# A routed-expert block on one core: the slot table in DRAM with the slots of a tile 1208 bytes apart

**Profile.** How to read it: one execution, slowest core, us unless ns; L and a number is a source line. 1 busy time by engine, 2 the same in 40 slices (tenths; PEclk the granted TensorE clock), 3 DMA queues, 4 the chain that set the end, 5 groups by cost and what they waited for, 6 DMA issues and landing times.

```text
span 333.3 us, 5188 instructions
## 1 busy us (share of the span) xinstructions
PE 282.7 (85%) x1316; PEld 204.9 (61%) x1316; DVE 190.7 (57%) x496; ACT 127.7 (38%) x239; POOL 196.7 (59%) x208
## 2 busy tenths in 40 slices
PE   3889899289957696998969797999999999999980
PEld 1244355045535575776747675788888888888860
DVE  2698878997897576686334342444544454445440
ACT  2679667124757331322321321333233323332320
POOL 5189988358885687355675635555646455644313
PEclk9999799655997597999999799999999999999996
DMA  7999999845974536666396447756857646866344
GB/s 219 339 388 325 308 337 350 326 130 95 163 142 108 141 113 33 97 96 83 77 95 74 86 64 102 155 82 116 139 109 127 110 83 94 157 111 103 47 59 63
DMA packets 27026, 48.69 MB, mean 146 GB/s; under 512 B 9524, under 2 KB 10296, under 8 KB 25976
## 3 DMA queue, kind: packets, MB, share of 16 engines
q0 software_dynamic: 9760, 20.49, 38.7%
q1 hardware_dynamic: 14408, 15.04, 15.3%
q10 hardware_dynamic: 2832, 12.85, 13.1%
HBM read 28.51 MB, written 19.85 MB: 145 GB/s over the span
## 4 chain that ended last, share of the span: by engine, by line
DMA 40%; issue 20%; DVE 12%; POOL 11%; PE 11%; ACT 2%; POOLq 2%; SPq 0%; ACTq 0%; DVEq 0%
DMA out<-rows,slot 32%; POOL rows L438 4%; DMA out<-rows 4%; POOL out L457 4%; POOL slot_table L425 3%; PE bank L902 3%; PE bank L895 2%; PE bank L917 2%; DVE w_lo L834 2%; DVE rows L695 2%; DMA rows<-in_x 2%; POOLq L449 1%; PE bank L934 1%; DMA slot_table<-entry,slot_index 1%; DVE w_hi L672 1%
## 5 line engine op out<-in xcount | busy, mean ns | idle before, releaser
L457 POOL DMA_INDIRECT out<-rows,slot x39 | 62.5, 1602 | 73.8 <-DMA out<-rows,slot 40.7
L986 PE MATMUL bank<-w_hi,xt_hi 128*128 x156 | 65.4, 419 | 0.9 <-issue 0.9
L813 DVE TENSOR_TENSOR xt_lo<-bank,xt_hi 128x512 fp32r<-128x512 f32 x39 | 27.0, 691 | 64.3 <-ACT xt_hi L581 54.7
L987 PE MATMUL bank<-w_lo,xt_hi 128*128 x156 | 61.7, 395 | 0.0
L988 PE MATMUL bank<-w_hi,xt_lo 128*128 x156 | 61.5, 394 | 0.0
L602 ACT ACTIVATE rows<-bank,slot 128x512 f32<-128x512 f32 x39 | 26.8, 688 | 63.1 <-PE bank L1015 29.8
L438 POOL DMA_INDIRECT rows<-xn_rows,slot x39 | 39.2, 1004 | 18.3 <-issue 11.8
L589 ACT ACTIVATE rows<-bank 128x256 f32<-128x256 f32 x39 | 15.0, 385 | 84.4 <-PE bank L988 76.7
L425 POOL DMA_INDIRECT slot_table<-entry,slot_index x32 | 33.5, 1047 | 17.7 <-DVE slot_index L776 8.9
L1013 PE MATMUL bank<-w_hi,gt_hi 128*128 x78 | 31.5, 404 | 10.3 <-DVE gt_lo L830 9.8
L819 DVE SCALAR_TENSOR_TENSOR rows<-rows,bank 128x256 f32<-128x256 f32 x39 | 16.3, 419 | 37.9 <-ACT rows L589 34.3
(11 more groups left out here) (128 smaller groups left out, 456.3 us busy)
## 6 DMA issues: line engine op xcount, KB each, us to landing
w_lo<-in_w ACTq DMA_DIRECT2D x8, 1024.0 KB, 7.4
xn_rows<-w_hi SPq DMA_DIRECT2D x17, 256.0 KB, 8.9
rows<-in_x SPq DMA_DIRECT2D x16, 256.0 KB, 4.5
out<-rows SPq DMA_DIRECT2D x16, 256.0 KB, 5.6
w_lo<-in_w ACTq DMA_DIRECT2D x8, 512.0 KB, 6.9
w_hi<-in_ctx_t SPq DMA_DIRECT2D x4, 256.0 KB, 5.5
slot<-slot_table SPq DMA_DIRECT2D x39, 1.0 KB, 1.7
rows<-xn_rows,slot POOLq DMA_INDIRECT x39
```

Of the source, the lines that this page charges most:

```text
L457: pool.indirect_dma_start(out=out[0:SPARE + P * READY[segment(i)], :], out_offset=bass.IndirectOffsetOnAxis(ap=slot[:, i, 0:1].bitcast(U32 ...
L813: dve.tensor_tensor(xt_lo[:, i % 2].rearrange("p k s -> p (k s)"), ps_x[i % 2][:], xt_hi[:, i % 2].rearrange("p k s -> p (k s)").bitcast(F32),
L986: pe.matmul(ps_h[i % 2][:], xt_hi[:, i % 2, k, :], hi, start=(k == 0), stop=False)
L987: pe.matmul(ps_h[i % 2][:], xt_hi[:, i % 2, k, :], lo, start=False, stop=False)
```

**Starting point.**

- Median of three runs: 338.5 us (337.24, 338.5, 344.83)
- The profiled execution: 335.28 us
- Its span: 333.3 us
- PE busy: 282.7 us, 85%
- POOL busy: 196.7 us, 59%
- DVE busy: 190.7 us, 57%
- ACT busy: 127.7 us, 38%
- Mean granted clock of PE: 0.925 of full speed

**Reference program.**

```python
x = x + tanh(g_xattn) * softmax(scores(ctx_512) * layernorm(x))      # 4 x 512 rows of 512
h = layernorm(x).reshape(-1, 512)                                   # 2048 tokens
routing = sigmoid(h @ Wg.T)                                         # 8 experts
_, top = top_k(routing + bias, 2)                                   # each token goes to 2 of them
w = take(routing, top); w = w / w.sum(-1, keepdims=True)
out = sum over the two experts e of  w_e * W2[e] @ (silu(W1[e] @ h) * (W3[e] @ h))
x = x + tanh(g_ffn) * out
```

**Patch.** Slot s now lies in row (s mod 128) * 151 + s div 128 of the same table, so that the 128 slots of one tile of the list are 151 rows, or 1208 bytes, apart, and neighbouring tiles of the list stand in neighbouring columns of 8 bytes. The regions of the experts, which were 16 KB apart, are now 16 columns, or 128 bytes, apart. DVE works out the row from the slot with three more operations for each group of tiles. `list_tiles` now counts columns where it counted rows, with as many operations as before. The tensor, the number and the size of the accesses, and the start-up write of the table stay as they are.

```diff
+        by_place = table[:].rearrange("(p i) c -> p i c", p=P)
...
-        WT = 8
+        WT = 11
...
-                row = sp.value_load(list_row[0:1, i:i + 1], min_val=0, max_val=ROWS - P)
-                sp.dma_start(slot[:, i, :], table[ds(row, P), :]).then_inc(s_slot_in[i % SLOT_SEMS], 16)
+                column = sp.value_load(list_row[0:1, i:i + 1], min_val=0, max_val=RPP - 1)
+                sp.dma_start(slot[:, i:i + 1, :], by_place[:, ds(column, 1), :]).then_inc(s_slot_in[i % SLOT_SEMS], 16)
...
-                dve.tensor_reduce(slot_index[:, g % 2, 0:n], parts[:, 0:n], AX_X, ALU.add).then_inc(s_slots, 1)
+                weight_step(g, 9, dve.tensor_reduce(slot_of[:, 0:n], parts[:, 0:n], AX_X, ALU.add))
+                weight_step(g, 10, dve.tensor_scalar(place[:, 0:n], slot_of[:, 0:n], P - 1, None, ALU.bitwise_and))
+                weight_step(g, 11, dve.scalar_tensor_tensor(out=by_tile[:, 0:n], in0=place[:, 0:n], scalar=float(P * RPP - 1),
+                                                            in1=slot_of[:, 0:n], op0=ALU.mult, op1=ALU.add))
+                dve.tensor_scalar(slot_index[:, g % 2, 0:n], by_tile[:, 0:n], 1.0 / P, None, ALU.mult).then_inc(s_slots, 1)
...
-                list_step(k, 7, dve.tensor_scalar(row_step[one], row_step[one], float(P), float(REGION), ALU.mult, ALU.add))
+                list_step(k, 7, dve.tensor_scalar(row_step[one], row_step[one], float(REGION // P), None, ALU.add))
...
-                list_step(k, 9, dve.tensor_scalar(first_row[one, 0:n], position[one, 0:n], used[one, k, 0:1], float(P),
-                                                  ALU.add, ALU.mult))
+                list_step(k, 9, dve.tensor_scalar(first_row[one, 0:n], position[one, 0:n], used[one, k, 0:1], None,
+                                                  ALU.add))
```

More of the change, by code:

```diff
@@ L157, in flamingo_routed_block @@
         parts = sb("parts", [P, MOST, 2, E])
+        slot_of, place = rank[:, :, 0:2].bitcast(I32), rank[:, :, 2:4].bitcast(I32)
+        by_tile = rank[:, :, 4:6]
         slot_index = sb("slot_index", [P, 2, MOST, 2], U32)
@@ L357, in _ @@
             sp.wait_ge(s_table_start, 2)
-            sp.dma_start(table[:].rearrange("(p i) c -> p (i c)", p=P),
+            sp.dma_start(by_place.rearrange("p i c -> p (i c)"),
                          table_start.rearrange("p i c -> p (i c)")).then_inc(s_start_out, 16)
@@ L465, in _ @@
             pool.memset(before[:], 1.0).then_inc(s_set, 1)
-            pool.iota(slot_number, pattern=[[1, RPP]], base=0, channel_multiplier=RPP).then_inc(s_numbers, 1)
+            pool.iota(slot_number, pattern=[[P, RPP]], base=0, channel_multiplier=1).then_inc(s_numbers, 1)
             pool.memset(table_start[:, :, 1], 0).then_inc(s_table_start, 1)
```

**Predicted.** PE sets the pace late in the second stage; before 215 us, adds delayed behind scatters make it wait. +1.6 - 1.4 - 7.4 - 0.8 = -8.0 gives 327.3 us, scaled to a 330.4 us median; range 326 to 341.

**Outcome.** New time over old: 0.967, so faster.

The changed kernel takes 326.2 us (median of four runs, 325.27 to 328.74) against 338.2 of the kernel before (four runs beside them): a ratio of 0.967, 95% interval 0.960 to 0.974. Ratios leave out executions that took over 1.5% more than the fastest of their kernel; medians include them. The prediction was 330.4 us. The profiled execution took 325.86 us with a span of 323.9, against 335.28 and 333.3: 9.4 us less.

What follows compares the result with a forecast made beforehand.

Steps and rivals of the forecast that it cites:

- That the places are what is dear: Scatters to the slot table: writes queue for one place, so spreading them removes the delay; forecast 330.4 us, chance 0.67.
- the rival of 8 bytes: Scatters stay at 2.5 us because each write is small; only DVE's operations are left, 340.1 us; chance 0.17.
- The rival that a part of the price stays: Tokens of different experts still write close together, so half the later-stage gain is lost: 335.3 us; chance 0.08.
- The strided loads: Rival: loads of 128 slots cost 4.67 us instead of 1.7, with writes as dear as before: 346.2 us; chance 0.08.
- Some 2.5 us for each scatter: Group 0's 14 scatters to the slot table: claimed price of each, where POOL's issue takes 0.97 us.
- A scatter at the price of a read, 1.7 us,: Spread scatters land as fast as a read of the same 128 places, 1.7 us from issue, with no queue behind.
- -7.4 for PE's waits: Second stage, 155 to 215 us: of 8.6 us of PE's waits, 7.4 go (4.5 to 8.6) as adds land sooner.
- the prediction's third item: Last scatter lands some 2 us sooner, shortening POOL's 5.60 us gather wait for tile 15's slots; counted within the 8.6.
- -0.8 for the clock: PE's granted clock, 0.92 at 175 to 190 us after waits, recovers: -0.8 us (0 to -1.2).
- +1.6 and -1.4 up to the second stage: Three DVE operations per group cost +1.6 us (0.7 to 2.1); quicker scatters where stages meet give -1.4 (0 to -1.4).
- the strong end of the forecast's own range: Total with all terms at their most favourable, +0.7, -1.4, -8.6 and -1.2: -10.5 us, or 327.9 us as median.
- its line of 331.7: Total time below which the change counts as faster, about 2% or 6.8 us under 338.5; chance of faster 0.45.

Runs made afterwards that it cites:

- The runs of the writes by themselves: Kernels without the block, only scatters, waits and adds over many layouts: eight scatters take 20.8 us in the layout of before, 11.2 in the changed one.
- group 2's scatters: Kernel before with the ten scatters for the third group of tiles left out, last five tiles' tokens going to no expert: 322.1 us, ratio 0.965.
- the timed run on the layout before: Kernel before, old layout kept, with three DVE operations of the same form added that give the slot back: 338.94 us, ratio 1.009.
- the version with 34 KB: Kernel before with each slot in row 2s, neighbours 16 bytes and regions 34 KB apart, no DVE operation added: 326.17 us, ratio 0.981.
- the later runs: Changed kernel timed again on one chip beside two layouts with neighbours 16 bytes apart; the changed kernel took 324.76 us, ratio 0.976 to the kernel before.

**Why the prediction held, step by step.**

**That the places are what is dear** was chosen against the rival of 8 bytes, and it is right: in the kernel and by themselves, writes of 8 bytes cost less once they are moved, with number and size unchanged. The picture behind it, writes queuing for one place because neighbours lie side by side, is right only in part. All 128 side by side wait 2.91 us; it is eight regions 16 KB apart that make it 7.9 to 11.0, and the change moved both the neighbours and the regions. The rival that a part of the price stays, since tokens of different experts still write close together, does not hold: by itself the changed layout waits 1.42 us, like every single run of writes 16 bytes or more apart, and adds behind its scatters are as quick as others. The strided loads are no bound: by themselves they land in 1.5 to 1.8 us at every distance. In the changed kernel the median is 2.2 us (1.7 before), but a second profile of the kernel before has 2.1, so the difference is not the stride.

**Some 2.5 us for each scatter** was read from group 0's 14 scatters, from the first start to SP's first load. The runs of the writes by themselves, with 2.2 to 2.6 us each, bear the figure out, but not the way to it: the same division gives 2.4 us in the changed kernel (34.3 us by 14), because other work of POOL stands between the scatters.

**A scatter at the price of a read, 1.7 us,** was the bound that was taken, and it was too low: the page gives a median of 2.7 us to landing for the changed kernel's scatters, and the last one takes 3.3 us, past the 2 to 3 that it was to take. Against 6.0 in the kernel before, that is enough for the adds.

**-7.4 for PE's waits** is the term that was too large. PE's idle time over the ten tiles fell by 5.6 us, from 10.0, which has the 8.6 of the earlier trace rows and 1.3 just ahead of them, to 4.4. One wait of 1.3 us (for DVE's `rows`) has nothing to do with scatters, since it is also there without them. The 3.1 for `gt_lo` are not there without group 2's scatters. The prediction left 1.2 us standing, for a run of serial adds. The largest of these waits, 2.0 us, has another path, the one that the prediction's third item had counted as shortened: the last scatter, the load of tile 15's slots, the gather that waits for it, and the add of tile 10, which stands behind that gather in POOL's order. Tile 10 is scaled by 182.3 us and added only at 188.59. The gather's wait fell from 5.60 to 4.47 us and no further, since the load is issued only when the last scatter has landed.

**-0.8 for the clock** is the term that was too small. The ten tiles' matmuls take 2.8 us less. The granted clock is 0.97 of full speed in the window before and 1.00 after, which by estimate makes 0.03 * 61.7 = 1.9 us of it. The prediction looked at 175 to 190 us alone and took 0.8 of the 1.2 us there; in the kernel before PE also ran at 0.94 from 190 to 200 us, which is 0.6 more. The other 0.9 us can be the ends of the waits themselves. In an unbroken row of PE's timeline a matmul starts every 0.23 us; at the wait shown above the last one before it stands with its whole 0.39 us, and the first one behind it 0.33 us ahead of the next, so a wait adds some 0.26 us of busy time. Three waits fewer (four in place of seven) are some 0.8 us. That is an estimate and was not tested.

**+1.6 and -1.4 up to the second stage** can't be told apart. Both are there in the rows: three operations are 0.6 us for group 0, and SP's wait of 3.1 us is gone. Together they were to make +0.2; tile 0 is scaled 0.1 us earlier. But two profiles of the kernel before differ by 1.8 us at this point, so this is no measurement of either. By the timed run on the layout before the operations cost 0.9% or 3 us (0.2 to 1.7%), which includes the 1.6; by the version with 34 KB and without them, nothing that can be measured.

In the ten tiles, then, -5.6 and -2.8 make -8.4 where -7.4 and -0.8 make -8.2: the sum is right because one term was too large by as much as the other was too small, and that was luck. The rest of the 9.4 us by which the spans differ comes from the 1.2 ahead of tile 4, less some 0.2 at the two ends. Those 1.2 are not shown to come from the adds there: PE's busy time in that stretch falls from 21.6 to 19.9 us at a granted clock of 0.93 and 1.00, and in the second profiles it is the changed kernel that has the 0.93.

**From the profile to the median.** On the profile's scale the forecast was 327.3 us, and 325.86 came. The scaling to 330.4 us assumed that the new profile too would lie 1% under its median; it lies 0.1% under it. That is 2.8 of the 4.2 us between 330.4 and 326.2, more than any term. So the time fell below the strong end of the forecast's own range, 327.9, and just inside the whole range, at its lower edge of 326. On the chip of the later runs the kernels are 2.4% apart and not 3.3%.

Two sentences of the prediction don't follow from its numbers. The middle of 327.9 to 336.1 is 332.0, which lies above its line of 331.7. And with the operations at +1.6 us, slow loads would make the kernel slower at once, not from 0.2 us on. Neither bears on the forecast. Of its signs, the waits from 155 to 215 us came to 3.1 us instead of about 1.

**What to carry to other kernels.**

When many small writes go out by an indirect DMA, look at where the writes of one DMA fall: side by side in few regions at a round distance they hold up everything behind them on the DMA engines, and here spreading neighbours to 64 bytes or more ended that, moving the regions apart by a constant a good part of it, at little or no cost. A high DMA share at few GB/s, and large transfers that are slow only behind small ones, are the rows that show it. To judge a change in a stage of which the start wanders, measure between two marks inside that stage: here the total time scattered by over 1%, while the stage repeated within 1.4 us of 190 to 198. And check a forecast term by term, since two errors can cancel.

**What was not expected of the hardware.**

Eight scatters of 128 writes of 8 bytes in eight regions are waited for 1.42 us, as short as any layout, when the regions are 1 KB apart (and the scatters 64 KB), and 5.9 to 11.0 us when they are 4 to 32 KB apart. The high price takes both near neighbours and such regions: all 128 side by side in one run wait 2.91 us, and regions of 16 KB with neighbours 64 bytes apart 1.42. The Trainium skill, "DMA: Bandwidth & Descriptors", section Latency and other measured facts, tells of slow copies where rows of 16 KiB lie 2 MiB or more apart, which a few KiB more mend and 192 bytes don't. The runs here agree in kind, with far smaller distances: 128 bytes more than 16 KB left 7.42 us, 512 bytes more 2.25. What in the memory or the DMA engines the regions share, no run here shows.
